# LSTM inputs copied by GpSimd into contiguous areas, and the three-node stage in units of twelve batches

## What was changed

The stages are now numbered 1 to 5 by z. Period 3 is stage 3 (120 batches, five rounds of two streams of 12, 504 columns) and stage 4 (the last 8 batches, one round of two streams of 4, 168 columns); period 4 is stage 5. For stages 3 to 5, GpSimd copies each unit's input, high and low parts, from its strided place in H to a contiguous slot; TensorE reads it there. Stages 3 and 4 have three slots each, in an area that an earlier part of the kernel has left free; stage 5 has four, in a new area of 8 KB per partition. A copy waits for the period before to have written its batches, and for the matmuls of the unit that used the slot last. Periods 1 and 2 are as they were.

```diff
-LSTM_BATCHES = {1: 4, 2: 8, 3: 8, 4: 16}
+PERIOD = {1: 1, 2: 2, 3: 3, 4: 3, 5: 4}
+LSTM_BATCHES = {1: 4, 2: 8, 3: 12, 4: 4, 5: 16}
+FIRST_BATCH = {1: 0, 2: 0, 3: 0, 4: 120, 5: 0}
+ITERS = {1: 16, 2: 8, 3: 5, 4: 1, 5: 4}
+PACK_SLOTS = {3: 3, 4: 3, 5: 4}
...
+        def packed(z, i, part=None):
+            cols = LSTM_BATCHES[z] * (N // PERIOD[z])
+            at = i % PACK_SLOTS[z] * 2 * cols
+            if part is None:
+                return pack_area[z][:, at:at + 2 * cols]
+            return unit(pack_area[z][:, at + part * cols:at + (part + 1) * cols], z)
...
+            def pack(z, it, step, stream):
+                L, p, nb = PLAN[z], PERIOD[z], LSTM_BATCHES[z]
+                i, first = 2 * step + stream, FIRST_BATCH[z] + it * 2 * nb + stream * nb
+                gp.wait_ge(h_ready, units_before(2 if p == 3 else 4, first + nb) + H_AHEAD)
+                reader = it * 2 * p + i - PACK_SLOTS[z]
+                if reader >= 0:
+                    at, reader = divmod(reader, 2 * p)
+                    _, g, _ = unit_offsets(reader % 2, reader // 2)
+                    gp.wait_ge(gate_psum, at * L['gates'] + L['gates0'] + g + len(gates_of(reader // 2)))
+                source = Hv[:, first:first + nb, :, step:step + p * (N // p - 1) + 1:p]
+                target = packed(z, i).rearrange("p (k b w) -> p b k w", k=2, w=N // p)
+                pool.tensor_copy(target, source).then_inc(packed_ready, 1)
+
+            for z in PACK_SLOTS:
+                for it in range(ITERS[z]):
+                    for step in range(PERIOD[z]):
+                        for stream in range(2):
+                            pack(z, it, step, stream)
...
                             pe.wait_ge(gate_ready, it * L['gates'] + (L['gates0'] + GATES_AHEAD + read))
+                            if z in PACK_SLOTS:
+                                pe.wait_ge(packed_ready, it * (2 * p) + (packs0[z] + 2 * s + a + 1))
                             for gi in gates_of(s):
...
-                                    x_hi, x_lo = (windows(p, it * (2 * nb) + a * nb, s, k) for k in range(2))
+                                    if z in PACK_SLOTS:
+                                        x_hi, x_lo = (packed(z, 2 * s + a, k) for k in range(2))
+                                    else:
+                                        x_hi, x_lo = (windows(z, it, a, s, k) for k in range(2))
                                     high_passes(dst, m, x_hi, True)
                                     ins = low_pass(dst, m, x_lo, s == 0)
```

More of the change, by code:

```diff
@@ L58 @@
 I_, G_, F_, O_ = range(4)
-LSTM_BATCHES = {1: 4, 2: 8, 3: 8, 4: 16}
+STAGES = range(1, 6)
+PERIOD = {1: 1, 2: 2, 3: 3, 4: 3, 5: 4}
[3 more added lines that the diff above has]
+PACK_SLOTS = {3: 3, 4: 3, 5: 4}
 LO_SCALE = 2048.0
@@ L78, in lstm_plan @@
     plan, units, gates, prods = {}, 0, 0, 0
-    for p in range(1, SKIPS + 1):
-        iters = NB // LSTM_BATCHES[p] // 2
+    for z in STAGES:
+        p, iters = PERIOD[z], ITERS[z]
         per_gates = 2 * sum(len(gates_of(s)) for s in range(p))
         per_prods = 2 * (p - 1)
-        plan[p] = dict(iters=iters, units0=units, gates0=gates, prods0=prods,
+        plan[z] = dict(iters=iters, units0=units, gates0=gates, prods0=prods,
                        units=2 * p, gates=per_gates, prods=per_prods)
@@ L91, with units_before @@
 PLAN, UNITS = lstm_plan()
+def units_before(z, batch):
+    if z in (3, 4):
+        z = 3 if batch <= FIRST_BATCH[4] else 4
+    L, p, nb = PLAN[z], PERIOD[z], LSTM_BATCHES[z]
+    it, stream = divmod(-(-(batch - FIRST_BATCH[z]) // nb) - 1, 2)
+    return L['units0'] + it * L['units'] + 2 * (p - 1) + stream + 1
 def unit_offsets(stream, step):
@@ L148, in build_program @@
         work = sb("work", [N, 12 * CW])
-        normal, turned = sb("normal", [N, 2 * CW]), sb("turned", [N, 2 * CW])
+        normal_turned = sb("normal_turned", [N, 4 * CW])
+        normal, turned = normal_turned[:, 0:2 * CW], normal_turned[:, 2 * CW:4 * CW]
+        pack_area = {3: normal_turned[:, 0:3 * CW].bitcast(F16), 4: normal_turned[:, 3 * CW:4 * CW].bitcast(F16),
+                     5: sb("pack_area", [N, 4 * CW])[:, :].bitcast(F16)}
         taken = [0]
@@ L244, in build_program @@
         gate_psum, gate_ready, c_ready, tanh_ready = sem("gate_psum"), sem("gate_ready"), sem("c_ready"), sem("tanh_ready")
+        packed_ready = sem("packed_ready")
         h_ready, cell_prod, product_ready, hi_ready = sem("h_ready"), sem("cell_prod"), sem("product_ready"), sem("hi_ready")
@@ L252, in rows4, with windows, unit @@
             return a.rearrange("p (b d) -> p b d", d=N)
[L254 to L259, removed]
+        def windows(z, it, stream, step, part):
+            p, nb = PERIOD[z], LSTM_BATCHES[z]
+            return Hv[:, bass.ds(it * (2 * nb) + (FIRST_BATCH[z] + stream * nb), nb), part, step:step + p * (N // p - 1) + 1:p]
+        def packed(z, i, part=None):
[4 more added lines that the diff above has]
+            return unit(pack_area[z][:, at + part * cols:at + (part + 1) * cols], z)
+        def unit(t, z):
+            nb, nw = LSTM_BATCHES[z], N // PERIOD[z]
             return t[:, 0:nb * nw].rearrange("p (b w) -> p b w", w=nw)
@@ L566, in _ @@
             A_.activation(sign_tmp[:, 51:52], small[:, 30:31], ACT.Sigmoid)
-            for p in range(1, SKIPS + 1):
-                L = PLAN[p]
+            for z in STAGES:
+                L, p = PLAN[z], PERIOD[z]
                 with act.Fori(0, L['iters']) as it:
@@ L579, in gates @@
                             c = (p - 1) * GATES + GATE_BLOCK[gi]
-                            A_.activation(unit(gate_slot[a][gi], p), unit(bank[4 * a + gi], p), GATE_FUNC[gi],
+                            A_.activation(unit(gate_slot[a][gi], z), unit(bank[4 * a + gi], z), GATE_FUNC[gi],
                                           bias=bias_cols[:, c:c + 1],
@@ L586, in tanh_c @@
                         act.wait_ge(c_ready, it * L['units'] + (L['units0'] + u + 1))
-                        A_.activation(unit(tanh_slot(a, p), p), unit(c_slot[a], p), ACT.Tanh).then_inc(tanh_ready, 1)
+                        A_.activation(unit(tanh_slot(a, p), z), unit(c_slot[a], z), ACT.Tanh).then_inc(tanh_ready, 1)
                     if p == 1:
@@ L778, in low_pass @@
                 return mm(dst, w_hi_small[:, m * N:(m + 1) * N], lo, start=False, stop=last)
+            packs0 = {3: 0, 4: PLAN[3]['iters'] * 6, 5: PLAN[3]['iters'] * 6 + 6}
             pe.wait_ge(weights_split, 3)
@@ L782, in _ @@
             pe.wait_ge(state_ready, GROUPS * GROUP + STATES_AHEAD)
[L783 to L787, removed]
+            for z in STAGES:
+                L, p = PLAN[z], PERIOD[z]
+                if z > 1:
+                    pe.wait_ge(h_ready, L['units0'] - PLAN[z - 1]['units'] + H_AHEAD)
+                    pe.wait_ge(gate_ready, L['gates0'] + GATES_AHEAD - len(gates_of(PERIOD[z - 1] - 1)))
                 with pe.Fori(0, L['iters']) as it:
@@ L796, in _ @@
                             pe.wait_ge(gate_ready, it * L['gates'] + (L['gates0'] + GATES_AHEAD + read))
+                            if z in PACK_SLOTS:
+                                pe.wait_ge(packed_ready, it * (2 * p) + (packs0[z] + 2 * s + a + 1))
                             for gi in gates_of(s):
-                                dst = unit(bank[4 * a + gi], p)
+                                dst = unit(bank[4 * a + gi], z)
                                 if p == 1:
@@ L810, in _ @@
                                 continue
-                            h_hi, h_lo = (unit(h_slot[a][:, k * CW:(k + 1) * CW], p) for k in range(2))
+                            h_hi, h_lo = (unit(h_slot[a][:, k * CW:(k + 1) * CW], z) for k in range(2))
                             pe.wait_ge(hi_ready, it * L['units'] + (L['units0'] + u - 1))
                             for n, gi in enumerate(gates_of(s)):
-                                dst = unit(bank[4 * a + gi], p)
+                                dst = unit(bank[4 * a + gi], z)
                                 m = (p - 2) * GATES + GATE_BLOCK[gi] + SPLIT_BLOCKS // 2
@@ L830, in turn_back @@
                 last.then_inc(h_turned, 1)
-            pe.wait_ge(h_ready, UNITS - PLAN[SKIPS]['units'] + H_AHEAD)
-            pe.wait_ge(gate_ready, PLAN[SKIPS]['gates0'] + PLAN[SKIPS]['iters'] * PLAN[SKIPS]['gates'] + GATES_AHEAD)
+            pe.wait_ge(h_ready, UNITS - PLAN[5]['units'] + H_AHEAD)
+            pe.wait_ge(gate_ready, PLAN[5]['gates0'] + PLAN[5]['iters'] * PLAN[5]['gates'] + GATES_AHEAD)
             for j in range(2):
@@ L1267, in _ @@
                 second_layer_sums(g)
-            for p in range(1, SKIPS + 1):
-                L, nb = PLAN[p], LSTM_BATCHES[p]
+            for z in STAGES:
+                L, p = PLAN[z], PERIOD[z]
                 with dve.Fori(0, L['iters']) as it:
@@ L1275, in cell_state @@
                         gates0 = L['gates0'] + GATES_AHEAD + g
```

(12 more changed lines are left out.)

## What the kernel has to compute

```python
for p in range(1, MAX_SKIP + 1):           # 1, 2, 3, 4
    nw = Tv // p                           # 128, 64, 42, 32 windows
    wins = h[:, :nw * p, :].reshape(Bv * nw, p, Hd)
    last = _lstm_last(Wih[p-1], Whh[p-1], bih[p-1], bhh[p-1], wins)
    idx = jnp.arange(nw) * p + (p - 1)
    h = h.at[:, idx, :].set(last.reshape(Bv, nw, Hd))

def step(carry, x_t):                      # one step of _lstm_last
    h, c = carry
    g = x_t @ Wih.T + h @ Whh.T + bias
    i, f, gg, o = jnp.split(g, 4, axis=-1)
    c = sigmoid(f) * c + sigmoid(i) * tanh(gg)
    h = sigmoid(o) * tanh(c)
```

## Where the time went without the edit

| | before |
|---|---|
| time, median of 3 | 1502.79 us (1502.63 to 1502.92) |
| profiled execution, its own time / its span | 1503.14 us / 1501.1 us |
| busy: PE / VectorE / ScalarE / GpSimd | 1256.4 / 1127.2 / 767.2 / 169.7 us |
| ScalarE's first gates of period 2, 3, 4 | at 925.68, 1054.84, 1229.41 us |
| last LSTM matmul ends | 1452.2 us |

### Its profile

How to read it: one execution, slowest core, us unless ns; L and a number is a source line. 1 busy time by engine, 2 the same in 40 slices (tenths; PEclk the granted TensorE clock), 3 DMA queues, 4 the chain that set the end, 5 groups by cost and what they waited for, 6 DMA issues and landing times.

```text
span 1501.1 us, 22976 instructions
## 1 busy us (share of the span) xinstructions
PE 1256.4 (84%) x5526; PEld 785.5 (52%) x5526; DVE 1127.2 (75%) x4562; ACT 767.2 (51%) x2031; POOL 169.7 (11%) x477
## 2 busy tenths in 40 slices
PE   5888887776436651599999999999999999999987
PEld 4666666666425541478788543333455543233235
DVE  6888888888999998488765688777777774554554
ACT  2344444445426650022677787777766664454430
POOL 4333333334400000111000000000000000000000
PEclk9999999999996665599999999999999999999995
DMA  8100000000000000000000000000000000000006
GB/s 246 44 1 1 1 1 1 1 1 1 1 0 0 0 1 0 0 0 0 1 0 0 0 0 0 0 0 0 1 0 0 0 0 0 0 0 0 0 28 196
DMA packets 23032, 19.86 MB, mean 13 GB/s; under 512 B 788, under 2 KB 17848, under 8 KB 22968
## 3 DMA queue, kind: packets, MB, share of 16 engines
q1 hardware_dynamic: 22968, 19.22, 4.5%
HBM read 10.83 MB, written 8.39 MB: 13 GB/s over the span
## 4 chain that ended last, share of the span: by engine, by line
PE 52%; DVE 33%; ACT 8%; issue 5%; DVEq 0%; ACTq 0%; POOL 0%; POOLq 0%
PE bank L605 52%; DVE work L856 12%; ACT work L580 5%; DVE step_cols L856 3%; DVE step_cols L963 2%; DVE work L1030 2%; ACT work L453 2%; DVE work L1032 2%; DVE work L955 1%; DVE work L1092 1%; ACT work L587 1%; DVE work L1280 1%; DVE work L958 1%; ACT step_cols L456 1%; DVE work L1090 1%
## 5 line engine op out<-in xcount | busy, mean ns | idle before, releaser
L605 PE MATMUL bank<-H,split_weights 128*128 x1224 | 371.5, 460 | 9.5 <-ACT work L580 7.4
L605 PE MATMUL bank<-work 128*128 128x1 f32 (+46 forms) x1050 | 294.1, 412 | 76.3 <-DVE work L856 52.5
L856 DVE SCALAR_TENSOR_TENSOR work<-work 128x12 f32<-128x12 f32 (+4 forms) x864 | 266.5, 339 | 76.7 <-ACT work L587 72.2
L580 ACT ACTIVATE work<-bank,bias_cols,sign_tmp 128x512 f32<-128x512 f32 (+1 forms) x408 | 259.5, 710 | 124.2 <-PE bank L605 124.0
L605 PEld LDWEIGHTS bank<-work 128*128 128x128 f32 x1050 | 244.1, 321 | 128.2 <-DVE work L856 114.3
L605 PEld LDWEIGHTS bank<-H,split_weights 128*128 128x128 f16 x1224 | 124.8, 103 | 228.0 <-issue 120.6
L605 PE MATMUL bank<-work,split_weights 128*128 128x512 f16 (+1 forms) x864 | 171.8, 347 | 0.8 <-DVE work L1299 0.7
L605 PEld LDWEIGHTS bank<-work,split_weights 128*128 128x128 f16 x864 | 84.4, 99 | 93.2 <-issue 16.1
L587 ACT ACTIVATE work<-work 128x512 f32<-128x512 f32 (+1 forms) x144 | 83.1, 581 | 96.8 <-DVE work L1286 60.5
L1282 DVE TENSOR_TENSOR work<-work 128x512 f32<-128x512 f32 (+1 forms) x72 | 43.8, 608 | 93.7 <-ACT work L580 93.7
L453 ACT COPY work<-bank 128x128 f32<-128x128 f32 (+63 forms) x127 | 27.1, 213 | 156.2 <-PE bank L605 156.2
(11 more groups left out here) (298 smaller groups left out, 1951.8 us busy)
## 6 DMA issues: line engine op xcount, KB each, us to landing
out_dram<-X SPq DMA_DIRECT2D x32, 256.0 KB, 2.3
w<-in_L_gnn_W_dram SPq DMA_DIRECT2D x2, 64.0 KB
wg<-in_L_gnn_Wg_dram SPq DMA_DIRECT2D x2, 64.0 KB
X<-in_x_dram SPq DMA_DIRECT2D x8, 0.5 KB, 10.9
adj_s<-in_adj_dram SPq DMA_DIRECT2D x1, 64.0 KB, 1.9
bias_rows<-in_L_gnn_b_dram SPq DMA_DIRECT2D x2, 0.5 KB
bias_rows<-in_L_gnn_bg_dram SPq DMA_DIRECT2D x2, 0.5 KB
bias_rows<-in_L_gnn_bih_dram SPq DMA_DIRECT2D x1, 8.0 KB
```

Source lines behind the costliest of these rows:

```text
L580: A_.activation(unit(gate_slot[a][gi], p), unit(bank[4 * a + gi], p), GATE_FUNC[gi], bias=bias_cols[:, c:c + 1], scale=1.0 if p == 1 else ...
L605: return T.matmul(dst, lhsT, rhs, start=kw.get("start", True), stop=kw.get("stop", True))
L856: return D.scalar_tensor_tensor(dst, in0, scalar, in1, op0, op1)
```

## Measured

New time over old: 0.9565, so faster.

The changed kernel takes 1437.61 us (median of 4, 1436.9 to 1438.18), the kernel before beside it 1502.86 us. The ratio is 0.9565, with a 95% interval of 0.9549 to 0.9582: 65 us faster, where 100 us were forecast.

The account below looks back on a forecast made before the run. TensorE's matmuls were taken to bound periods 3 and 4; making all contiguous would save 28 us (174.6 to 147) and 71 us (to 152), together about 100 us, giving 1402 us, range 1385 to 1432 us.

Parts of the forecast that it names:

- TensorE sets both stages before: Periods 3 and 4: TensorE, busy 50.00 of 50 us at full clock, ends last, so its matmuls' cost is the stages' cost.
- What contiguous reads are worth: All matmuls contiguous: period 3 takes 147 us (28 us saved), period 4 152 us (71 us saved), together about 100 us.
- The cost of a matmul: Contiguous matmuls: about 0.225 us each for 504 columns in period 3, 0.228 us in period 4.
- the small last round of period 3: Period 3's last round, 168 columns: bound by the chain through ScalarE and VectorE, estimated at 14 us.
- The copies fit into GpSimd's time: GpSimd, periods 3 and 4: 68 copies of 1.2 to 2.6 us fit, eight per 38 us round or six per 27.
- the 7 us at which GpSimd would have set both stages: Strongest contrary case: strided copies take 7 us each, 476 us against 398, kernel about 1580 us; slower overall given 0.04.
- GpSimd's traffic costs VectorE "a few us there": Period 3: VectorE has some 21 of 27 us, so slowdown by GpSimd's traffic could cost a few us.
- Stalls of about 1 us at a change of rounds: Stalls at the change of rounds: about 1 us added to period 4's 37 us, and 25.7 becomes 26.7 us in period 3.

## Afterwards

### Why the prediction was wrong

The main cause of the outcome: TensorE's strided reads were the limit of the stages for periods 3 and 4, and the copies took them away; but the copies' reads of SBUF hold up VectorE's operations with two operands there, and that gave back 37.7 us. With each slot filled only once, 10 copies for 68, the kernel took 1400.0 us, with all copies 1437.6 us, before 1502.9 us. So the contiguous reads in larger units are worth 103 us, and 65 us were left.

- **TensorE sets both stages before.** Right. It was busy for all of both stretches that were read, and when the stride alone came back in period 3, in units of twelve, that stage took 177.6 us with TensorE busy for 100 of 100 us.
- **What contiguous reads are worth, 147 and 152 us for the two stages and about 1402 us in all.** Right in the main for a kernel without the copies' cost: with the slots filled once the stages took 146.8 and 145.7 us and the kernel 1400.0 us. That it fits so closely is in part luck. The cost of a matmul was put a little high, at 0.225 to 0.228 us where the timeline has 0.213 to 0.216, the stalls at a change of rounds a little low, and the small last round of period 3, put at 14 us with no row behind it, took 15.4 us there and 17.0 us in the changed kernel.
- **The copies fit into GpSimd's time.** Right. They took 1.33 us on average, inside the forecast of 1.2 to 2.6 us and far from the 7 us at which GpSimd would have set both stages, and TensorE waited 0.5 us for them in all. But what they cost GpSimd was not what mattered.
- **GpSimd's traffic costs VectorE "a few us there", in period 3.** This step failed. It was named as a possible loss and put at nothing in the sum; it belonged there, in both stages, with 37.7 us. Period 3 took 167.8 us instead of 147, period 4 162.5 instead of 152. VectorE's own work was added up rightly, 21 of 27 us (20.3 of 25.7 us in full rounds without copies), but that left room for the copies only if their moment were free. A copy is released by the end of a unit's matmuls, which is just when VectorE starts on that unit's cell state. VectorE's busy time over the whole kernel went from 1116.9 us with the slots filled once to 1157.8 us, 40.9 us for 58 more copies, or 0.7 us each.
- **Stalls of about 1 us at a change of rounds.** This missed for the same reason. Three copies in a row fell on the last unit's cell state, two operations of 0.68 us took 1.5 us each, ScalarE had its tanh and the next gates late, and TensorE stood for 3.5 us, where without copies it waited for ScalarE for 0.56 us at the same place.
- **The clock was not in the sum.** Behind the 3.5 us the granted clock went to 1.2 GHz, and twelve matmuls took 5.22 instead of 2.71 us. A round of period 3 went from 25.7 to 30.7 us. TensorE ran at half its rate for some 5.8 us, from 1119.7 to 1125.5 us, which costs 2.9 us by our estimate; the other 2 us are longer standing (3.5 us, where a round of 25.7 us has 1.5 us beyond its 114 matmuls of 0.2125 us).

That it is the read is shown by one run: with each copy replaced by two fills of the same slot at the same moments, GpSimd was busier (294.4 us against 255.5) and the kernel took 1398.5 us. That the dose counts is shown by another: with each copy made twice it took 1481.8 us, and VectorE was busy for 1204.3 us. The Trainium skill says the same in its page "SBUF — State Buffer", section "Who interferes with whom": a VectorE instruction with two inputs in SBUF contends with a GpSimd instruction that reads SBUF, not with one that only writes it. The traces agree: 0.68 us became 1.5 us under a copy and stayed 0.68 us under a fill. The same section of the Trainium skill says that VectorE in a two-port mode contends with GpSimd, without the condition that GpSimd reads. This fits VectorE's conversion to float16, which reads one operand and took 1.20 instead of 0.60 us under a fill; in which mode it ran no trace here shows.

Period 3 is where the two parts of the change needed each other. Larger units with strided reads took 177.6 us, units of eight with copies 180.3 us, both 167.8 us, where 174.6 stood before. In units of eight VectorE had 36.0 of 50 us to do before the change, 15.7 us of a round of 21.8 us, and 114 contiguous matmuls at 0.1425 us (twelve take 1.71 us from start to start) are 16.2 us. So making them cheaper left VectorE almost no slack; with six copies a round it was busy for 78% of the time, some 17.5 us of a round of 22.5 us. Our reading is that the operations held by the copies filled that small distance and more; a run of units of eight without the copies' cost was not made.

A fix was only touched. Two of a round's copies, made to wait for the cell state of the round before's last unit, brought 1431.9 us: TensorE's wait for ScalarE halved, from 37.2 to 19.6 us, but waits for late copies took its place. More slots or other moments were not tried, nor another engine for the copies.

The share of the clock in the 37.7 us rests on reading single rounds; no run held the copies and kept TensorE's clock up.

### What to carry to other kernels

Before work is given to an idle GpSimd, ask what VectorE does at that moment: if both read SBUF and VectorE's operation has two operands there, add a good part of the copy's length to VectorE's chain (here 0.7 us of 1.33), not just the copy to GpSimd's sum. A stage that is limited by another engine can hide such holds: with strided reads in units of twelve, three copies for period 4 fell into 100 us in which TensorE had no gap. They show as soon as that engine is made faster. And look at the place where the pipeline has least slack (here the change of rounds): there a standing of 3.5 us cost TensorE's clock as well (one of 2.27 us did too, with the slots filled once), where 0.99 us did not.

### What was not expected of the hardware

- Strided reads of float16 by TensorE, per matmul, from starts of groups of twelve: a stride of two values 0.226 us for 512 columns, where the contiguous group beside it takes 0.229 us; a stride of three 0.340 us against 0.213 us for 504 columns; a stride of four 0.450 us against 0.217 us for 512. So a stride of two is nearly free and four costs twice the time. The rows for the stride of two are from period 2 before, twelve in 2.71 us:

```profile
995.93 2.91 PE L605 MATMUL bank<-work,split_weights 128*128 128x512 f16 x12
998.68 2.87 PE L605 MATMUL bank<-H,split_weights 128*128 x12
1001.39 2.75 PE L605 MATMUL bank<-work,split_weights 128*128 128x512 f16 x12
```

- An operation of VectorE held by a copy ended about 0.5 us after the copy, as if it had started only then. The copies seem to have been held as well: the shortest of 1008 values took 1.05 us, and where an operation of VectorE on H was under way when it started, one took 1.72 us.
- Waits of TensorE of 0.99 us at each change of rounds, as in period 2 before, never cost the clock; after the change it fell at each of the four changes between the full rounds of period 3.
